# Attention with a gated low-rank layer on eight cores: probabilities and V transposed by DMA, scores in two half buffers

## What was changed

The transposes of the probabilities and of V leave TensorE for transposing DMAs that SyncE issues, SBUF to SBUF. A step of more than 1024 keys is split into two halves of up to 1024 keys; the score buffer becomes two slots of 1024, the probabilities and their transposes three slots each. The mask is added by VectorE. Row maximum and row sum of two halves are merged by two small VectorE operations. The former PSUM bank for transposes is a third bank for projections. The blocks of queries run in descending order. `build_order` places operations by a rough clock, and up to 22 projection pieces of the last group are kept for the group in which they are needed. In the first stage the column sums use four groups of 32 output columns, and one more product averages and spreads them; statistics of the next token group run during K and V. The low-rank weights are loaded early into the second K and V buffers. The gate is written as (tanh + 1) times the PSUM value, without a copy on ScalarE. The copies of x into the output are issued group by group, from ScalarE's queue, instead of all eight behind the loads of x.

```diff
-G = 6
+G = 5
+def halves_of(s):
+    i, qb, _ = step_of(s)          # qb = 15 - (s % 32) // 2
+    r = s % 32
+    first = 48 * i + (2 * r if r < 16 else 16 + r)
+    nk = 128 * (qb + 1)
+    return [(first + h, k, min(nk, k + 1024)) for h, k in enumerate(range(0, nk, 1024))]
...
     # build_order: one step
+            for h in range(len(halves_of(s))):
+                items.append(("S", s, h))
...
+            for h, (_, k0, k1) in enumerate(halves_of(s)):
+                soon.append((scalar_free - 0.2, ("X", s, h)))
+                scalar_free += 0.25 + (k1 - k0) / 960.0
+            soon.append((scalar_free + 3.5, ("O", s)))
...
     # tensor_program, first stage
-                    nc.tensor.matmul(sums, ones[:, :], xn[:, ts, ch, :], start=(ch == 0), stop=(ch == NCH - 1))
+                for c in range(4):
+                    nc.tensor.matmul(sums[32 * c:32 * c + 32, :], ones[:, :], xn[:, ts, 4 * e + c, :],
+                                     start=(e == 0), stop=(e == 7))
...
+            def means(ts):
+                nc.tensor.matmul(sums, mean, p32[0], start=True, stop=True)
+                nc.tensor.matmul(sqs, mean, p32[1], start=True, stop=True).then_inc(sem["mean_mm"], 1)
...
     # tensor_program, a step
-                        E.wait_ge(sem["exp_done"], s)
+                        E.wait_ge(sem["exp_done"], n - 1)
+                    slot = S[:, 1024 * (n % 2):1024 * (n % 2) + 1024]
-                    nc.tensor.matmul(S[:, nk - 128:nk], idb[:, :], maskn[:, :],
-                                     start=False, stop=True).then_inc(sem["s_mm"], 1)
-                        m = nc.tensor.transpose(Tb16[:, 128 * (b % 8):128 * (b % 8) + 128],
-                                                pt[:, 128 * b:128 * b + 128], idb[:, :])
...
+                    for n, k0, k1 in halves_of(s):
+                        E.wait_ge(*av_ready(n))
+                        for k in range(k0, k1, 128):
+                            m = nc.tensor.matmul(Ob[:, 0:128],
+                                                 ptT[n % 3][:, k - k0:k - k0 + 128], vt[i % 2][:, k:k + 128],
+                                                 start=(k == 0), stop=(k == 128 * qb))
...
     # vector_program, a step
+                    if h == both:
+                        diag = S[:, 1024 * (n % 2) + k1 - k0 - 128:1024 * (n % 2) + k1 - k0]
+                        nc.vector.tensor_add(diag, diag, maskn[:, :]).then_inc(sem["masked"], 1)
-                    nc.vector.tensor_copy(ptT[:, c0:c1], Tb16[:, 0:c1 - c0]).then_inc(sem["t_ev"], 1)
...
     # scalar_program, a step
+                    if n >= 3:
+                        E.wait_ge(*av_ready(n - 3))
+                    nc.scalar.activation(pt[n % 3][:, 0:k1 - k0], S[:, 1024 * (n % 2):1024 * (n % 2) + k1 - k0], AF.Exp,
+                                         bias=negm[:, top:top + 1], scale=1.0,
+                                         accum_out=rsum[:, c + h:c + h + 1]).then_inc(sem["exp_done"], 1)
...
     # sync_program
+            def transpose_v(i, ts):
+                E.wait_ge(sem["kvq_free"], kvq_no(("V", i, ts)) + 1)
+                E.dma_start_transpose(vt[i % 2][:, block(ts)].rearrange("p (b d) -> p b d", d=128),
+                                      vT[:, :]).then_inc(sem["v_in"], 16)
...
+                elif it[0] == "X":
+                    n, k0, k1 = halves_of(it[1])[it[2]]
+                    E.wait_ge(sem["exp_done"], n + 1)
+                    if n >= 3:
+                        E.wait_ge(sem["o_mm"], step_of_half(n - 3) + 1)
+                    E.dma_start_transpose(ptT[n % 3][:, 0:k1 - k0].rearrange("p (b q) -> p b q", q=128),
+                                          pt[n % 3][:, 0:k1 - k0]).then_inc(av_ready(n)[0], 16)
```

More of the change, by code:

```diff
@@ L26, in step_of @@
 def step_of(s):
-    return s // 32, (s % 32) // 2, s % 2
-def rounds_of(s):
-    return 1 if step_of(s)[1] < 8 else 2
-def build_order():
[L38 to L79, removed]
@@ new lines, in step_of, with step_of_half, max_no, base_no @@
+    return s // 32, 15 - (s % 32) // 2, s % 2
+def halves_of(s):
[4 more added lines that the diff above has]
+    return [(first + h, k, min(nk, k + 1024)) for h, k in enumerate(range(0, nk, 1024))]
+def step_of_half(n):
+    r = n % 48
+    return 32 * (n // 48) + (r // 2 if r < 32 else r - 16)
+def max_no(s):
+    return sum(3 if len(halves_of(r)) == 2 else 1 for r in range(s + 1))
+def base_no(i, m):
+    return 16 * i + 15 - m
@@ new lines, in ts_order, with kvq_no, v_no, put_ready @@
+def ts_order(i):
+    return (0, 1, 2, 3) if i == 0 else (3, 2, 1, 0)
+def kvq_no(tile):
+    kind, i, ts = tile[0:3]
+    at = ts_order(i).index(ts)
+    if i == 0:
+        return 4 * at + {"K": 0, "V": 1, "Q": 2}[kind] + (tile[3] if kind == "Q" else 0)
+    return 16 * i + {"K": at, "V": 4 + at, "Q": 8 + 2 * at}[kind] + (tile[3] if kind == "Q" else 0)
+def v_no(i, ts):
+    return 4 * i + ts_order(i).index(ts)
+def build_order():
+    kvq = []
+    for p in range(1, NH):
+        tiles = [("K", p, ts) for ts in ts_order(p)] + [("V", p, ts) for ts in ts_order(p)]
+        tiles += [("Q", p, ts, j) for ts in ts_order(p) for j in range(2)]
+        kvq += [(t, k) for t in tiles for k in range(4)]
+    base_at = {}
+    for i in range(NH):
+        for n in range(16):
+            lead = 1 + (3 * n) // 15 if i < NH - 1 else 2
+            base_at.setdefault(max(0, 32 * i + 2 * n - lead), []).append(("F", i, 15 - n))
+    items, soon, late = [], [], []
+    clock, vector_free, scalar_free, open_av = 0.0, 0.0, 0.0, []
+    def put_ready(upto):
+        nonlocal clock
+        soon.sort()
+        while soon and (soon[0][0] <= clock or (soon[0][1][0] == "O" and soon[0][1][1] <= upto)):
+            it = soon.pop(0)[1]
+            items.append(it)
+            if it[0] == "O":
+                clock += 0.06 * (step_of(it[1])[1] + 1)
+    def put_piece(tile, k):
+        nonlocal clock
+        put_ready(-1)
+        items.append(("P", tile, k))
+        clock += 1.75
+        late[:] = [(c - 1, it) for c, it in late]
+        while late and late[0][0] <= 0:
+            items.append(late.pop(0)[1])
+        if tile[0] == "V" and k == 3:
+            late.append((1, ("VT", tile[1], tile[2])))
+    n = 8
+    for tile, k in kvq[:n]:
+        put_piece(tile, k)
+    for i in range(NH):
+        stop = min(64 * i + 42, len(kvq))
+        weight = [1.0 + 1.2 * step_of(s)[1] / 16.0 for s in range(32 * i, 32 * i + 32)]
+        base = sum(2 * len(base_at.get(s, [])) for s in range(32 * i, 32 * i + 32))
+        total, placed = stop - n + base, 0
+        for s in range(32 * i, 32 * i + 32):
+            pieces = [(t, k) for t in base_at.get(s, []) for k in range(2)]
+            target = round(total * sum(weight[:s % 32 + 1]) / sum(weight))
+            i2, qb2, j2 = step_of(min(s + 2, NSTEP - 1))
+            due = kvq.index((("Q", i2, qb2 // 4, j2), 3)) if i2 > 0 else 0
+            while n < stop and (placed + len(pieces) < target or s % 32 == 31 or n <= due):
+                pieces.append(kvq[n])
+                n += 1
+            placed += len(pieces)
+            put_ready(s - 3)
+            keys = 128 * (step_of(s)[1] + 1)
+            both = len(halves_of(s)) == 2
+            for h in range(len(halves_of(s))):
+                items.append(("S", s, h))
+            clock += keys / 2400.0
+            vector_free = max(vector_free, clock) + 0.5 + keys / 960.0 + (0.3 if both else 0.0)
+            scalar_free = max(scalar_free, vector_free)
+            for h, (_, k0, k1) in enumerate(halves_of(s)):
+                soon.append((scalar_free - 0.2, ("X", s, h)))
+                scalar_free += 0.25 + (k1 - k0) / 960.0
+            soon.append((scalar_free + 3.5, ("O", s)))
+            for tile, k in pieces:
+                put_piece(tile, k)
+    clock += 1000.0
+    put_ready(NSTEP)
@@ L80, in build_order @@
     return items
 def count_order(items):
-    ends, bank, before, rounds = {}, {}, {}, {}
-    last = [-2, -1]
+    ends, bank, prev = {}, {}, {}
+    last, holder = [-3, -2, 10 ** 6], [None, None, None]
     def begin(tile):
-        b = 0 if last[0] < last[1] else 1
-        bank[tile], before[tile] = b, last[b] + 1
-        last[b] = 10 ** 6
+        b = last.index(min(last))
+        bank[tile], prev[tile] = b, holder[b]
+        last[b], holder[b] = 10 ** 6, tile
     def end(tile):
@@ L101, in count_order @@
             end(tile)
[L102 to L107, removed]
+    last[2] = -1
     for it in items:
@@ L113, in count_order @@
                 end(it[1])
-        elif it[0] in ("T", "VT"):
-            rounds[it] = len(rounds)
-    return ends, bank, before, rounds
+    return ends, bank, prev
 def build_program():
@@ L162, in build_program @@
         konst = en(nc.sbuf_tensor("konst", [128, 1], F32))
-        negm = en(nc.sbuf_tensor("negm", [128, 4], F32))
-        rsum = en(nc.sbuf_tensor("rsum", [128, 4], F32))
```

(177 more changed lines are left out.)

219 lines of the change are left out of this document (94 added, 125 removed).

## The program it belongs to

```python
xn = _layernorm(x)                       # x [4, 2048, 4096]
q, k, v = xn @ Wq.T + bq, xn @ Wk.T + bk, xn @ Wv.T + bv   # 32 query heads, 16 of K and V, 128 wide
scores = einsum('bgkqd,bkld->bgkql', q, k) * SCALE         # causal
s = einsum('bgkql,bkld->bgkqd', softmax(where(causal, scores, -inf)), v)
# gate: base product plus the top 2 of 8 low-rank experts
base = xn @ base_W.T
w_dense = ...                            # softmax of xn @ router_W.T, top 2, normalised, 0 elsewhere
mid = einsum('bsd,edr->bser', xn, lora_A) * w_dense[..., None]
inc = einsum('bser,erd->bsd', mid, lora_B)
x = x + s * _silu(base + inc * SCALING)
```

## The kernel as it stood

| | before |
|---|---|
| time, median of 3 runs | 2016.8 us (2016.42 to 2017.22) |
| profiled execution: its own time | 2017.94 us |
| its span, slowest core (all: 2012.4 to 2016.4) | 2016.4 us |
| TensorE busy | 1862.9 us, 92% |
| VectorE, ScalarE, GpSimd busy | 804.6, 546.2, 149.8 us |
| chain that ended last | TensorE 84%, VectorE 7%, ScalarE 4%, issue 3%, DMA 1% |
| granted TensorE clock, mean by core | 0.986 to 0.989 of full speed |

### Its profile

How to read it: one execution, slowest core, us unless ns; L and a number is a source line. 1 busy time by engine, 2 the same in 40 slices (tenths; PEclk the granted TensorE clock), 3 DMA queues, 4 the chain that set the end, 5 groups by cost and what they waited for, 6 DMA issues and landing times.

```text
span 2016.4 us, 37274 instructions; the slowest of 8 cores (2012.4 to 2016.4 us)
## 1 busy us (share of the span) xinstructions
PE 1862.9 (92%) x14240; PEld 1179.4 (58%) x14240; DVE 804.6 (40%) x1425; ACT 546.2 (27%) x940; POOL 149.8 (7%) x206
## 2 busy tenths in 40 slices
PE   3788899999999999999999999999999999999775
PEld 1233346665666666665766566666666566665654
DVE  0444512345333443345234433344234533344554
ACT  3333102222222322233222322223222222232332
POOL 2000000000000000010000100000000000000100
PEclk9889899999999999999999999999999999999998
DMA  9999641213311322023211332142121332130111
GB/s 155 172 178 167 104 79 18 32 30 52 54 32 30 54 51 32 12 49 51 38 33 30 52 53 32 13 72 47 18 33 30 52 54 33 30 54 12 17 14 11
DMA packets 30521, 104.81 MB, mean 52 GB/s; under 512 B 4240, under 2 KB 21776, under 8 KB 21776
## 3 DMA queue, kind: packets, MB, share of 16 engines
q0 software_dynamic: 29088, 85.54, 26.7%
q1 hardware_dynamic: 1264, 16.89, 4.9%
HBM read 154.39 MB, written 33.55 MB: 93 GB/s over the span
## 4 chain that ended last, share of the span: by engine, by line
PE 84%; DVE 7%; ACT 4%; issue 3%; DMA 1%; DVEq 0%; ACTq 0%; SPq 0%; POOL 0%; POOLq 0%
PE pj L228 40%; PE pj L241 21%; PE Tb L343 6%; PE S L333 6%; PE Ob L353 5%; ACT pp L534 3%; DVE xn L391 2%; DVE xn L389 2%; DMA bv<-bvi 1%; PE S L309 1%; PE S L264 1%; PE S L270 1%; DVE negm L436 1%; PE pj L247 1%; PE S L334 1%
## 5 line engine op out<-in xcount | busy, mean ns | idle before, releaser
L228 PE MATMUL pj<-xn,wr 128*128 128x512 bf16 x3840 | 902.2, 381 | 11.9 <-DVE xn L391 11.8
L228 PEld LDWEIGHTS pj<-xn,wr 128*128 128x128 bf16 x3840 | 359.1, 98 | 387.1 <-issue 24.3
L241 PE MATMUL pj<-wfs,xn 128*128 128x256 bf16 x4096 | 484.6, 273 | 0.0
L241 PEld LDWEIGHTS pj<-wfs,xn 128*128 128x128 bf16 x4096 | 391.4, 98 | 51.1 <-issue 0.2
L534 ACT ACTIVATE pp<-S,negm 128x128 bf16<-128x128 f32 (+15 forms) x256 | 298.7, 1167 | 277.6 <-DVE negm L436 222.0
L436 DVE TENSOR_REDUCE negm<-S 128x1 f32<-128x128 f32 (+15 forms) x256 | 328.5, 1283 | 6.0 <-PE S L334 3.3
L444 DVE COPY pp<-Tb 128x1024 bf16<-128x1024 bf16 (+7 forms) x384 | 204.7, 533 | 278.5 <-PE Tb L343 277.0
L343 PE MATMUL Tb<-idb,pp 128*128 128x128 bf16 x2176 | 183.8, 219 | 49.1 <-ACT pp L534 29.1
L343 PEld LDWEIGHTS Tb<-idb,pp 128*128 128x128 bf16 x2176 | 146.0, 97 | 121.8 <-issue 80.7
L607 POOL DMA_DIRECT2D out<-gt x128 | 109.1, 852 | 1331.3 <-DVE gt L463 1305.0
L545 ACT ACTIVATE th<-pj 128x256 f32<-128x256 f32 x128 | 49.2, 384 | 572.4 <-PE pj L247 572.4
(11 more groups left out here) (65 smaller groups left out, 639.6 us busy)
## 6 DMA issues: line engine op xcount, KB each, us to landing
wr<-wkqv POOLq DMA_DIRECT2D x31, 1024.0 KB, 9.0
xn<-xb POOLq DMA_DIRECT2D x16, 1024.0 KB, 76.1
wfs<-wf POOLq DMA_DIRECT2D x16, 1024.0 KB, 12.7
out<-gt POOLq DMA_DIRECT2D x128, 128.0 KB, 3.1
wfs<-wkqv POOLq DMA_DIRECT2D x2, 1024.0 KB, 48.1
lB<-lBi POOLq DMA_DIRECT2D x8, 64.0 KB, 15.4
out<-xsel SPq DMA_DIRECT2D x8, 55.2
rt<-rti POOLq DMA_DIRECT2D x1, 64.0 KB, 50.7
```

The costliest lines, as they stand in the source:

```text
L228: m = nc.tensor.matmul(dst[:, :], w[:, 128 * ch:128 * ch + 128], xn[:, ts, ch, :], start=(ch == 0), stop=(ch == NCH - 1))
L241: nc.tensor.matmul(dst, xn[:, m // 4, ch, 128 * (m % 4):128 * (m % 4) + 128], wfs[:, 256 * ch:256 * ch + 256], start=(ch == 0), stop=False)
```

## A guess before measuring

The prediction took TensorE as the bound, with 84% of the chain of waits. Its terms, 121 + 15 + 7 + 30 + 45 + 53 - 5 = 266 us off 2017, gave about 1750 us, range 1695 to 1845.

## Measured

New time over old: 1.038, so slower.

The changed kernel takes 2098.8 us, the median of 4 runs (2084.9 to 2117.5), against 2016.9 us before: the ratio is 1.038, with a 95% interval of 1.032 to 1.044. It is slower by 82 us where 266 us less were forecast. In some executions the cores of one die show a lower granted clock and take longer; the ratios and their intervals here leave these out.

The account below looks back on a forecast made before the run.

Parts of the forecast that it names:

- charge of 5 us: Main stage: new waits for DMA transposes, with 256 KB landing in about 2.3 us against roughly 4 us per half.
- The gain on TensorE: Attention loop: transposes of probabilities 121 us, mask products 15, V transposes 7 off TensorE; waits for exponentials 30 less.
- The first stage: Head of the kernel: statistics lines in four column groups 33 us less, normalising under the Q projections another 20 us.
- The end: Last head: descending blocks and 22 kept projection pieces take 45 us off the 55 us idle in its final 216.
- The way to slower: Transposing DMA at a third of the load's pace, 7 us per 1024 keys, ends near 2145 us; slower had chance 0.12.

## Afterwards

### Why the prediction was wrong

The main cause: the transposes of the probabilities, moved to DMA, made TensorE stand. With them alone left out, the changed kernel took 1782.6 us instead of 2098.8, so they cost 316 us, more than the 234 us that the rest of the change gave. The step of the prediction that failed is its charge of 5 us for these waits: TensorE's waits for the transposes were 247.7 us in the profile, 193.1 of them while a 1 MB weight load was in flight. Without the weight loads of the main stage, with all transposes kept, the waits were 90.7 us and the time 1894.1 us.

Point by point:

- The gain on TensorE was forecast right. Transposes, mask and V transposes off TensorE and shorter waits for the exponential were summed to 173 us, 21.6 us for each of 8 head groups. Without the DMA transposes a group took 198.0 us against 222.0 before: 24.0 us.
- The first stage was forecast at 53 us less and gave 46: the base products behind it start at 250.72 instead of 296.84 us on the chain of waits. It ends on a load of weights that takes 28.4 us to land.
- The end was forecast at 45 us less, out of 55 us in which TensorE was idle in the last 216 us. Without the DMA transposes it was still idle for about 40 of the last 216 us, so some 15 us came of it. The spans agree: the 2016.4 us before and the 1781.0 us without the transposes differ by 235.4, and 46 for the start and 8 times 24.0 for the groups already make 238.
- The charge of 5 us for new waits set a landing of about 2.3 us, taken from the pace of a weight load, against about 4 us that a half of a step has on TensorE. As an average that was sound: the median landing is 3.2 us. But an average over a stage says nothing of a DMA that runs beside others. Each head group has six loads of 1 MB, four of the projections' weights (wr) and two of the base product's (wfs), and one copy of 2 MB of x into the output; the 105 transposes beside a weight load took 6.7 us on average, up to 14 us.
- Two things made each late landing dear. TensorE takes its work in order, and the order of work leaves 3.5 us between an exponential and its product with V; with 8.0 us instead, one number in the code, the kernel took 1974.0 us. And the granted clock falls beside a stop: in 662 to 673 us, of which TensorE stood 7.1, it was 0.53, and 16 base products right behind the stop took 3.36 instead of 1.91 us. Mean clocks of 0.936 in the changed kernel and 0.990 without the transposes are 268 and 36 us at the lower level (twice the missing share, times the span). The spans of the two differ by 311 us, and 248 of them are seen as waits. The 4096 base products were busy for 516.4 instead of 485.7 us; that the clock makes up most of the other 63 us is likely, but no run tried it by itself.
- The way to slower that the prediction named, a DMA that is steadily slow at 7 us for 1024 keys, was not what happened. Undisturbed transposes land in about 3 us. It was bursts, not pace; that the 2145 us of that way lie near the measured time is chance.
- Issuing the copies of x group by group, which the prediction left without a price, is part of the same loss. With them back in the first stage the waits fell from 247.7 to 200.1 us and the time to 2087.4 us; most of it was given back where the copies then held up the weights, for 53 us.

Why a transpose is late beside a load is seen in the packets. In 4 us with a load in flight the DMA engines were full, and 85 of the load's packets of 8 KB passed beside 57 of the transposes' 256 B; in the next 4 us, with the load nearly through, 1309 of the small ones passed. So the two share the DMA engines packet by packet, and the small ones get few bytes through. Little was lost ahead of that: the 35 landings over 8 us exceed the median of 3.2 us by 270 us together, and 38 of these went into the issuing instructions on SyncE, over their median of 1.2 us.

One thing stays open. Cutting the weight loads in eight pieces, two in flight, made landings over 8 us rare (12 instead of 35, all beside a copy of x), but the weights came late and the kernel took 2199.8 and 2209.9 us, so what a cut without that lateness would give is not known. Nor is it known whether the shorter bursts or the smaller packets, 1 KB instead of 8 KB, made them rare.

The Trainium skill, in "DMA: Bandwidth & Descriptors", section "Rules for kernel authors", says that DMAs issued from different engines all run on the same 16 DMA engines and interleave. The trace agrees: transposes that SyncE issues took 6.7 us beside loads that GpSimd issues, and 3.4 us otherwise. The same section of the Trainium skill advises to issue a DMA early, compute, and wait late; the run that put the product with V 8.0 instead of 3.5 us behind the exponential agrees, with 125 us off.

### What to carry to other kernels

When work moves from an engine to DMA, price it by the landing beside the largest transfer of the stage and not by its mean, and look in the profile before for every load that will be in flight with it. Where an engine that works in order reads the landing, give the order that much distance, or keep the bursts away; here 4.5 us more distance decided between 4% slower and 2% faster. A move of other transfers is part of the price: a copy taken out of the start lands beside something else.

### What the runs showed of the hardware

- With no weight load beside it, a transposing DMA from SBUF to SBUF landed 2.2 us after its issue at the least for 128 keys (32 KB); for 1024 keys (256 KB) it was 3.0 us at the least and 3.2 us in the median. 256 KB in 3.2 us are 82 GB/s, landing included. The Trainium skill, in "Advanced Engine Details and Errata", section "X-Bar Transpose (TRN2)", expects 350 to 400 GB/s; a single transpose of this size stays far below that, and the measurement decides. Most of its time does not grow with the size: 224 KB more cost 0.8 us, by which some 280 GB/s is an estimate for the part that grows.
- Packets of a load and of transposes shared the DMA engines in turn: in 4 us 85 packets of 8 KB passed beside 57 of 256 B, while a transpose was waiting for them.
- Even a transpose of 512 keys, issued 0.6 us behind a 1 MB load, held TensorE until 669.11 us, 11.1 us after its issue.
- Around a stop of 9.03 us the granted clock was 0.53 over 11 us, so mostly at its lower level of 1.2 GHz, in a stage that ran at 1.00 before the change.
